# Three unread activations and exponents by a power on GpSimd, in an eight-layer kernel on eight cores

### Which function is being tuned?

```python
x = x + tanh(g_xattn[0]) * L0_xattn(layernorm(x), ctx, ctx)      # softmax: exp
x = x + tanh(g_ffn[0])   * L0_ffn(layernorm(x))                  # selu: exp
x = x + tanh(g_xattn[1]) * L1_xattn(layernorm(x), ctx, ctx)      # exp
x = x + tanh(g_ffn[1])   * L1_ffn(layernorm(x))                  # gelu
x = x + tanh(g_xattn[2]) * L2_xattn(layernorm(x), ctx, ctx)      # exp
x = x + tanh(g_ffn[2])   * L2_ffn(layernorm(x))                  # silu, by tanh
x = x + tanh(g_xattn[3]) * L3_xattn(ctx, ctx, layernorm(x))      # exp
x = x + tanh(g_ffn[3])   * L3_ffn(layernorm(x))                  # gates: exp; experts: gelu

# L3_ffn, the head: 8 parts of 16 features for each token, 16 experts, 2 taken
t = (x @ Wm + bm).reshape(bs * L * 8, 16)
w = softmax(t @ expert_emb)
topw, topi = top_k(w, 2)
hmid = gelu(einsum('td,edi->tei', t, W1) + b1)
eo = einsum('tei,eio->teo', hmid, W2) + b2
out = (take(eo, topi) * topw).sum(1).reshape(bs, L, d) @ Wo + bo
```

### Which lines change?

A constant `euler` (128x1) is filled with e. On POOL, each half's list gets a step that raises it to the power of the shifted logits, in place of the activation `Exp` on ACT. ACT's preparation gets three steps at its end, each an activation of one column into a tile that nothing reads: Gelu, Exp, Gelu. All four long order tables are other ones; their texts are left out here.

```diff
     "layer_act": (*attention_steps(0)[1], *attention_steps(1)[1], "f1_qxT", "f1_gelu", "f1_sq", "f1_qhT",
                   *attention_steps(2)[1], "l3_q", "l3_exp", "l3_pT",
-                  "f3_h", "f3_exp", "f3_stack", "f3_gT_0", "f3_gT_1", "f3_gT_2", "f3_gT_3"),
+                  "f3_h", "f3_stack", "f3_gT_0", "f3_gT_1", "f3_gT_2", "f3_gT_3"),
...
+        euler = sb("euler", [P, 1])
+        unread = sb("unread", [P, 3])
...
                 pool.memset(spread[:], 0.0).then_inc(sem("spread_zero"), 1)
+                pool.memset(euler[:], math.e)
...
                 yield from inverse_root()
                 yield from add_bias(4, LN_OF_FFN[3])
+                yield
+                pool.wait_ge(*part_of(h, "f3_lgm"))
+                pool.tensor_tensor(gates[h][:].rearrange("p h e -> p (h e)"), euler[:].to_broadcast([P, H3 * E3]),
+                                   oh[h][:, 0, :], ALU.pow).then_inc(sem(f"gates_exp_{h}"), 1)
...
                 act.activation(wo3[:], ps[0:DK3, v_bank, 2 * DK3:2 * DK3 + P], ACT.Copy).then_inc(sem("l3_keys"), 1)
 
+                for n, name in enumerate((ACT.Gelu, ACT.Exp, ACT.Gelu)):
+                    yield
+                    act.wait_ge(sem("log_alpha"), 1)
+                    act.activation(unread[:, n:n + 1], log_alpha[:], name)
...
-                    yield
-                    act.wait_ge(*part_of(h, "f3_lgm"))
-                    act.activation(gates[h][:].rearrange("p h e -> p (h e)"), oh[h][:, 0, :], ACT.Exp)\
-                       .then_inc(sem(f"layer_act_{h}"), 1)
...
                     yield
-                    dve.wait_ge(*part_of(h, "f3_exp"))
+                    dve.wait_ge(*of(h, "gates_exp", 1))
```

More of the change, by code:

```diff
@@ L112 @@
     "POOL": (
-        "p a b a b p49 b p a p24 a2 p a p2 b p b p b p4 a2 p a2 b3 a2 b3 a b a3 b2 a b3 a2 b a2 b a2 b3 "
+        "p2 b a2 b p51 b a p23 a p b2 a p5 b p a p2 a4 b3 a2 b3 a b a3 b2 a2 b5 a4 b3 a2 b "
     ),
     "PE": (
[6 rows of a table removed]
[6 rows of a table added]
     ),
     "ACT": (
[4 rows of a table removed]
[4 rows of a table added]
     ),
     "DVE": (
[7 rows of a table removed]
[6 rows of a table added]
     ),
```

### What did one profiled run look like?

The page is one execution under the profiler, slowest core; times in us unless marked ns, Lnnn a source line. Parts: engine busy times, 40 slices in busy tenths (PEclk is TensorE's granted clock), DMA queues, the critical chain, the costliest instruction groups (busy, mean ns, idle before and its releaser), DMA issues.

```text
span 260.6 us, 5265 instructions; the slowest of 8 cores (256.3 to 260.6 us)
## 1 busy us (share of the span) xinstructions
PE 213.2 (82%) x1930; PEld 157.3 (60%) x1938; DVE 178.0 (68%) x610; ACT 131.8 (51%) x287; POOL 91.7 (35%) x127
## 2 busy tenths in 40 slices
PE   2767986999999989998524799888998859888986
PEld 1554674899989856564213547557897636354544
DVE  5657858167567598978886568786784755877623
ACT  3248952257473464763512647673121204789771
POOL 4543693999973106933032000000000111000640
PEclk9999999599999999999955559999999995999999
DMA  7729950159961001000000000000000000000000
GB/s 167 226 55 309 303 204 0 35 127 325 322 212 33 1 14 69 0 3 1 4 0 0 0 0 3 1 3 0 3 0 3 0 1 0 3 0 3 3 3 20
DMA packets 5785, 15.99 MB, mean 61 GB/s; under 512 B 640, under 2 KB 3328, under 8 KB 5120
## 3 DMA queue, kind: packets, MB, share of 16 engines
q1 hardware_dynamic: 5760, 15.66, 19.5%
HBM read 14.35 MB, written 0.13 MB: 56 GB/s over the span
## 4 chain that ended last, share of the span: by engine, by line
PE 31%; DVE 11%; ACT 8%; issue 3%; POOL 1%; DVEq 0%
PE ps L781 5%; PE ps L613 4%; PE ps L853 3%; PE ps L579 3%; PE ps L768 2%; ACT pT L1096 2%; PE ps L840 2%; DVE ps L1258 2%; PE ps L627 1%; DVE pT L1273 1%; PE ps L671 1%; ACT rl L986 1%; PE ps L868 1%; POOL rstd L434 1%; ACT L1096 1%
## 5 line engine op out<-in xcount | busy, mean ns | idle before, releaser
L434 POOL TENSOR_TENSOR rstd<-vare,minus_half 128x1 f32<-128x1 f32 x20 | 11.8, 589 | 117.1 <-DVE vare L1216 109.2
L986 ACT ACTIVATE rl<-ps,nm 128x256 f32<-128x256 f32 x96 | 39.1, 475 | 18.7 <-DVE nm L1258 15.0
L613 PE MATMUL ps<-pack_first,rl 128*128 128x128 f32 x192 | 31.1, 294 | 5.6 <-ACT rl L986 4.8
L613 PEld LDWEIGHTS ps<-pack_first,rl 128*128 128x128 f32 x192 | 22.0, 147 | 15.3 <-ACT rl L986 12.8
L1258 DVE CUSTOM_DVE_ANT_0 ps<-ps,pack_mask 128x256 f32<-128x256 f32 x64 | 25.4, 453 | 2.2 <-PE ps L600 2.0
L1029 ACT ACTIVATE pT<-ps,log_alpha 128x512 f32<-128x512 f32 x18 | 12.4, 687 | 18.0 <-PE ps L713 16.9
L1335 DVE SCALAR_TENSOR_TENSOR pT<-pT,rl 128x512 f32<-128x512 f32 x18 | 13.5, 757 | 11.6 <-ACT rl L1030 8.9
L1273 DVE COPY pT<-ps 128x512 f32<-128x512 f32 x24 | 16.4, 685 | 6.8 <-PE ps L613 6.8
L713 PEld LDWEIGHTS ps<-xT,pack_l 128*128 128x128 f32 x144 | 20.5, 205 | 0.9
L600 PE MATMUL ps<-kS,qS 128*128 128x256 bf16 x96 | 18.5, 292 | 2.4 <-DMA kS<-kp 1.6
L713 PE MATMUL ps<-xT,pack_l 128*128 128x128 f32 x144 | 20.4, 288 | 0.0
(11 more groups left out here) (247 smaller groups left out, 437.6 us busy)
## 6 DMA issues: line engine op xcount, KB each, us to landing
pack_ffn<-in_ffn SPq DMA_DIRECT2D x1, 3140.0 KB, 20.5
pack_l<-in_l SPq DMA_DIRECT2D x3, 1024.0 KB, 10.7
pack_l<-in_l SPq DMA_DIRECT2D x3, 512.0 KB, 7.5
pack_lora<-in_lora SPq DMA_DIRECT2D x1, 1536.0 KB, 10.6
kS<-kp SPq DMA_DIRECT2D x36, 32.0 KB
pack_ffn<-in_ffn SPq DMA_DIRECT2D x1, 768.0 KB, 15.4
pack_att<-in_att SPq DMA_DIRECT2D x1, 641.0 KB, 14.4
pack_att<-in_att SPq DMA_DIRECT2D x1, 576.0 KB, 5.6
```

The costliest lines, as they stand in the source:

```text
L613: last = pe.transpose(bank(rot[n % 2], k * T, T), rl[h][:, n % 2, k * P:(k + 1) * P], W["ident"])
L986: ins = act.activation(rl[h][:, n % 2, k * S:(k + 1) * S], bank(rot[n % 2], k * S, S), ACT.Exp, bias=nm[h][:, g, j + k:j + k + 1], scale=- ...
```

### What were the times without the change?

| | before |
|---|---|
| time, median of 3 runs (lowest to highest) | 262.23 us (261.0 to 263.09) |
| profiled execution: time; span of its slowest core | 262.42 us; 260.6 us |
| spans of the 8 cores | 256.3 to 260.6 us |
| busy: PE, DVE, ACT, POOL | 213.2, 178.0, 131.8, 91.7 us |
| granted PE clock, mean of the slowest core | 0.921 |
| table loads on ACT | 6, of 1.28 us each |
| start of the five after the first | 126.19, 146.18, 222.48, 232.27, 234.47 us |
| input of the first Gelu (line 1400, DVE) | written from 126.76 to 127.50 us |
| head's largest logits subtracted (line 1488, DVE), half a | 220.12 to 220.39 us |
| the same, half b | 232.58 to 232.87 us |
| first read of half a's exponents (line 1503, DVE) | 224.41 us |

### What happened to the run time?

Run time went up by 12.8%.

| | before | after |
|---|---|---|
| time, median (lowest to highest) | 262.51 us (261.0 to 263.09), 4 runs | 296.31 us (295.48 to 296.48), 4 runs |
| ratio, with 95% interval | | 1.1279 (1.1242 to 1.1316) |
| spans of the 8 cores in the profiled run | 256.3 to 260.6 us | 290.5 to 293.7 us |
| table loads on ACT | 6 | 4 |

What follows compares the result with a forecast made beforehand. Where the change acts, ACT was taken to bound the kernel for short stretches, through four table loads in the chain of waits. Terms 0.8 + 1.28 + 1.9 = 4.0 us, three quarters kept (3 us), gave 259.2 us, range 256.6 to 262.4 us.

Steps and rivals of the forecast that it cites:

- likeliest with a power under 5 us: POOL, each half's power of 128 columns: at least about 1 us, likeliest under 5 us, for the forecast of 259.2 us.
- The way to the other side: Head: power of 8 us or more, gates 4 us late, PE stops at transposes, 263.5 us; slower by over 1%: 0.10.
- The slack of up to 4 us a half: Head: sums read 4.1 us (b) after exponents began, 4.0 us (a) after logits shifted; up to 4 us cost nothing.
- The sum of 4.0 us: ACT's table loads and half b's exponents: 0.8 + 1.28 + 1.9 = 4.0 us expected off the chain of waits.
- three quarters of its 4.0 us: Whole kernel: the other half's work partly fills every wait, so three quarters of the sum, 3 us, reach the end.
- The unread Exp gives 0.8 us: Ahead of the third attention's exponents: load at 146.18 us moves into ACT's idle time, counted 0.8 of 1.28 us.
- The unread Gelu takes the load at 222.48 us off the chain, 1.28 us: Head, on ACT: the unread Gelu should take this table load off the chain of waits, 1.28 us.
- Half b's exponents and the two loads around them, 1.9 us: Head, on ACT: loads at 232.27 and 234.47 us vanish with the exponents between, 2.87 us, of which 1.9 us counted.

### Why was the prediction wrong?

**The cause of the result.** The kernel became 33.8 us slower (262.51 to 296.31 us) because raising e to 128 columns takes POOL 20.75 us for each half, and DVE, whose order is fixed, stands 18.15 and 17.07 us at the step that waits for it, and PE behind DVE. With the power replaced by a multiplication of the same tiles at the same place, nothing else changed, the kernel took 257.94 us and the operation 0.40 us. The two powers are 40.7 us longer than two such multiplications, and the time 38.4 us. Of the 37.5 us between the two profiled spans, 35.3 lie between the start of a power and the read of its result, and 3.4 in the work behind the two stops, where PE was granted a mean clock of 0.65 and 0.86 in place of 1.00; up to the first power the changed kernel was 1.2 us ahead.

**The step that failed: "likeliest with a power under 5 us".** The prediction had two durations, 589 ns for a power of one column and 456 ns for an addition of 128 columns. It said "at least about 1 us" for a power of 128 columns, and then took a low value as the likeliest. But that was the bottom of what the rows allowed, not their middle: one column of power took longer than 128 columns of addition. The trace before also has a subtraction on POOL (by line and form: busy us, mean ns, idle before):

```profile
L313 POOL TENSOR_TENSOR pack_rows<-pack_rows,row_parts 128x36 f32<-128x36 f32 x1 | 0.3, 255 | 0.1
```

If all by which the power's 589 ns exceed these 255 ns were paid again for each of 128 columns, the power would take about 43 us, an estimate at the upper end. The measured durations lie between: 580 ns for 1 column, 10,539 for 64 and 20,749 for 128. From 64 to 128 columns that is 159.5 ns a column, from 1 to 64 it is 158. So of the 580 ns of one column some 0.16 us were the column's, and some 0.42 us were paid once. The power of one column has other operands than the two long ones; that the same line runs through all three, and that the halves' powers differ by 6 ns, gives no sign that the values matter.

For an addition the Trainium skill, in "GPSIMD Engine Reference", section "3.1 Elementwise — side-by-side cycle accounting", gives 4497 ns for 2048 columns with two inputs, from which about 2.2 ns a column is an estimate. The multiplication here rose from 292 ns for 64 columns to 398 ns for 128, or 1.7 ns a column, of the same order. The power's 159.5 ns is some 95 times the multiplication's 1.7.

**The way to the other side was named, and its size was not.** The prediction said that a power of 8 us or more would bring each half's gates 4 us late, stop PE in order at their transposes and end at 263.5 us. That is 4.3 us above its forecast of 259.2 us, about one of the two delays; the runs show both, 18.1 and 17.2 us, one behind the other. The mechanism happened for half b, at just those transposes (16.9 us). For half a the stop came at another place: in the new order half b's class attention lies behind the step of DVE that waits for half a's power, and PE waited 18.0 us for it. The slack of up to 4 us a half, read from the kernel before, was about right: of the 20.35 us by which each operation grew, 2.3 were covered in half a and 3.2 in half b. With 20.75 us for a power the prediction's own numbers give 259.2 + 2 x 16.75 = 292.7 us. So the path was mostly right and the duration was not; what it also lacked is the slower work behind each stop, 1.9 and 1.5 us.

**The sum of 4.0 us was met by luck, with other parts.** With a multiplication in place of each power the kernel was 4.05 us faster than before (261.99 to 257.94 us). The prediction expected only three quarters of its 4.0 us to reach the end.
- "The unread Exp gives 0.8 us": it gives nothing. With the multiplication and without any unread operation the kernel took 257.73 us, the same. The load stood in the chain of waits before, but in the new order ACT waits 0.96 us for DVE even after it. The chain shows what came last, and not how soon after it the next input was there.
- "The unread Gelu takes the load at 222.48 us off the chain, 1.28 us": the unread Gelu does nothing, as it stands behind a Gelu of the head. With the multiplication the load ran at 218.94 us with the unread operations and at 219.11 us without them. It came ahead of 222.48 us by the new order (220.23 us with the exponents still on ACT) and by half a's exponents leaving ACT.
- "Half b's exponents and the two loads around them, 1.9 us": this term held. Exponents on ACT against a short operation on POOL, both with the new orders, is 260.12 against 257.94 us, 2.2 us, with half a's exponents in it.
- What was counted as nothing, the other order tables, gave 1.9 us together with the unread Gelu and Exp (261.99 to 260.12 us), and in the kernel with the multiplication the unread operations had no share that can be measured.

**The table loads.** Each takes 1.28 us in every kernel here. The Trainium skill, in "ScalarE: Activation LUTs", section "What ACT_TABLE_LOAD costs", has the same 1283 ns and adds a drain of 1380 ns, 2.66 us a switch. No such drain shows at this kernel's loads. Before the change an activation ended at 232.25 us, the load ran from 232.27 to 233.55 us, and the exponents began at 233.56 us. The measurement decides, and a switch is priced at 1.28 us here, less whatever ACT would have waited.

### What carries over to other kernels?

Before a function moves to GpSimd, ask what it costs for each column, and take the upper end seriously: a power of one column that costs more than an addition of 128 is the warning, and 128 columns of it cost 20.75 us where ACT needed 0.31 us and two loads of 1.28 us. Then look at what waits in order behind the step that waits for it, here the other half's attention, and expect the work behind a long stop to run slower too: 3.4 us here. A table load in the chain of waits is worth no more than the time to the next thing that its activation waits for, here nothing of 1.28 us; look at that before moving it. And an unread operation that is to bring a table must stand ahead of the first real use in the engine's order; here two of three stood behind it.

### What did the runs show of the hardware?

- POOL's power costs by the column, 159.5 ns each for 128 partitions of f32: 580 ns for 1 column, 10,539 ns for 64, 20,749 ns for 128. A base read as one column 128 times or as a full tile makes no difference (20,749 and 20,801 ns).
- The mean granted clock of PE on the slowest core was 0.866 with the powers, where PE stood still for long, and 0.913 with the multiplication. Around the first stop of the kernel after (columns: window, length, busy us of PE, of its weight loads, DVE, ACT and POOL with instructions, granted clock, DMA share, GB/s):

```profile
221.00:225.00 4.00, 0.34 (x8) 0.07 (x8) 0.00 (x0) 0.60 (x1) 4.00 (x1) 1.00 0.00 0
225.00:239.00 14.00, 0.00 (x0) 0.00 (x0) 0.45 (x3) 0.00 (x0) 13.45 (x1) 0.52 0.00 0
239.00:245.00 6.00, 5.23 (x29) 2.77 (x30) 4.01 (x21) 2.56 (x5) 1.09 (x2) 0.50 0.01 3
247.00:249.00 2.00, 1.85 (x33) 1.53 (x33) 1.81 (x12) 1.57 (x3) 0.00 (x0) 1.00 0.00 0
```

  PE stopped at 221.34 us. The clock was still granted in full, the upper of its two levels (2.4 GHz), until 225 us; over the rest of the stop its mean was 0.52, which is the lower one (1.2 GHz) for nearly all of it. It was at 0.50 up to 245 us, while PE was already busy for 5.23 of 6.00 us. A matmul of 512 columns (L846) took 0.61 us there, at 240.02 us, and 0.39 us at 220.59 us, before the stop. The second stop shows the same: 0.50 in its last 10 us and in the 6 us behind it. The work behind the stops was 1.9 and 1.5 us longer than with the multiplication, where the clock was 1.00. The clock is the difference that the traces show there, and no run held it fixed. PE's busy time over the whole span does not show it (216.4 us against 216.2 us).
